# First layer's expert tiles with stationary weights, and a 128 + 64 contraction in the second attention

## The diff under test

In the first mixture the weights become the stationary side. Each row is dispatched with its last 64 values written twice (ROW0 grows from 208 to 272 values), so that two 128x128 transposes give the first 128 values, and the last 64 on both halves of the partitions. The inner layer then comes out turned, as six blocks of 128x128: six matmuls contract over 128 partitions and six over 64, alternately on the lower and the upper half of the partitions. GpSimd copies the tile's 128x768 weights and VectorE its 128x384 weights and six bias columns to fixed buffers (two of each). ScalarE applies gelu and the bias per block, straight into the operand of the output layer; the six transposes and VectorE's copy of 128x768 are gone. PSUM buffers of rows, inner layer and output are doubled. In the second attention queries, keys and values contract over 128 and 64, the 64s placed on either half of the partitions; the normalised rows get their last 64 values twice, by one more VectorE instruction each, and the output of g-2 moves ahead of the values of g+1.

```diff
+KA = 128
+KH = D - KA
+DX = D + KH
+ROW0 = DX + 2 * E0
...
+                for s in range(2):
+                    g = 2 * r + s
+                    op = pool.tensor_scalar(xr0[g % 4][0:R, D:DX], h[0:R, g, KA:D], mv0[0:R, g, 0:1], rs0[0:R, g:g + 1],
+                                            ALU.subtract, ALU.mult)
...
+            def expert_weights0(t):
+                e = pool.value_load(etab0[t:t + 1, 0:1], min_val=0, max_val=E0 - 1)
+                if t >= 2:
+                    pool.wait_ge(s_hp, t - 1)
+                pool.tensor_copy(w1s[t % 2], w1_t[:, bass.ds(e * F0, F0)]).then_inc(s_w1s, 1)
+
+            pool.wait_ge(s_tab0, TAB0)
+            pool.wait_ge(s_w1, 16 * (E0 + 2))
+            expert_weights0(0)
+            expert_weights0(1)
             for t in range(NT):
+                if t + 2 < NT:
+                    expert_weights0(t + 2)
                 pool.wait_ge(s_dst0, t + 1)
                 pool.wait_ge(s_yt0, t + 1)
                 pool.indirect_dma_start(rows_y0, bass.IndirectOffsetOnAxis(dst0[t % 4][:, :], 0),
...
             def gelu(t):
                 act.wait_ge(s_hp, t + 1)
-                if t:
-                    act.wait_ge(s_hTp, t)
-                act.activation(hg[:, :].rearrange("p (b f) -> p b f", b=2), ps[:, 1:3, 0:F0 // 2], ACT.Gelu).then_inc(s_hg, 1)
+                act.wait_ge(s_b1c, t + 1)
+                if t >= 2:
+                    act.wait_ge(s_yp, t - 1)
+                for m in range(FB0):
+                    act.activation(hT0[t % 2][:, m, :], bank[1 + 2 * (t % 2) + m % 2][:, m // 2 * TS:(m // 2 + 1) * TS], ACT.Gelu,
+                                   bias=b1c[t % 2][:, m:m + 1]).then_inc(s_hg, 1)
...
+            def tile_expert0(t):
                 e = dve.value_load(etab0[t:t + 1, 0:1], min_val=0, max_val=E0 - 1)
+                if t >= 2:
+                    dve.wait_ge(s_hg, FB0 * (t - 1))
+                dve.tensor_copy(b1c[t % 2][:, :], b1_t[:, bass.ds(e * FB0, FB0)]).then_inc(s_b1c, 1)
+                if t >= 2:
+                    dve.wait_ge(s_hp, t - 1)
+                dve.tensor_copy(w1hs[t % 2], w1h_t[:, bass.ds(e * (F0 // 2), F0 // 2)]).then_inc(s_w1hs, 1)
...
+                for m in range(FB0):
+                    pe.matmul(to(m), w1s[t % 2][:, m * 128:(m + 1) * 128], xt0[t % 2][:, 0, :], start=(m < 2), stop=False)
+                for m in range(FB0):
+                    of = slice(m % 2 * KH, (m % 2 + 1) * KH)
+                    mm = pe.matmul(to(m), w1hs[t % 2][of, m // 2 * 128:(m // 2 + 1) * 128], xt0[t % 2][of, 1, :],
+                                   start=False, stop=(m >= FB0 - 2))
                 mm.then_inc(s_hp, 1)
 
-            def turn_hidden(t):
-                pe.wait_ge(s_hg, t + 1)
-                if t:
-                    pe.wait_ge(s_hT, t)
...
-            hidden(0, experts[0])
-            for t in range(1, NT):
-                turn_hidden(t - 1)
-                hidden(t, experts[t])
+            hidden(0)
+            for t in range(NT):
+                if t + 2 < NT:
+                    rows_in(t + 2)
                 if t + 1 < NT:
-                    experts[t + 1] = expert0(t + 1)
-                    rows_in(t + 1)
-                output(t - 1, experts[t - 1])
...
+                    hidden(t + 1)
+                if t + 2 < NT:
+                    experts[t + 2] = expert0(t + 2)
+                output(t, experts[t])
...
+                for m in range(6):
+                    if p == 0 and half and m % 2 == 0:
+                        pe.wait_ge(s_qc, (1, 3, 2)[m // 2])
+                    at = (6 * half + m) * 128
+                    pe.matmul(to(m), w1qkv[:, at:at + 128], xT1[p % 2][:, 0, :], start=(m % 2 == 0), stop=False)
+                for n, m in enumerate((0, 4, 1, 5, 2, 3)):
+                    of = slice(KH, 2 * KH) if m > 3 else slice(0, KH)
+                    at = (4 * half + m % 4) * 128
+                    mm = pe.matmul(to(m), wqkh[of, at:at + 128], xT1[p % 2][of, 1, :], start=False, stop=(m % 2 == 1))
+                    if m in (1, 5, 3):
+                        mm.then_inc(s_qkp, 1)
...
+                for b in range(2):
+                    of = slice(b * KH, (b + 1) * KH)
+                    mm = pe.matmul(bank[4 + b][0:R, 0:A1 // 2], xT1[g // 2 % 2][of, 1, t], wvh[of, :], start=False, stop=True)
                 mm.then_inc(s_v1p, 1)
```

More of the change, by code:

```diff
@@ L47 @@
 NT1 = (N_IMG * TOK * K1 - E1) // TS + E1
-ROW0 = D + 2 * E0
+KA = 128
+KH = D - KA
+DX = D + KH
+ROW0 = DX + 2 * E0
 ROW1 = D + 2 * E1
@@ L61, in vit_tower @@
               wqkv, bqkv, sel_w, sel_b, temp, wo, bo,
-              rt_w, rt_b, w1, b1, w2, b2, gam, bet,
-              wqkv1, wo1,
+              rt_w, rt_b, w1, w1h, b1, w2, b2, gam, bet,
+              wqkv1, wqkh1, wvh1, wo1,
               rt1_w, rt1_b, corr, w_gu, b_gu, ws_gu, bs_gu, w_down, b_down, ws_down, bs_down,
@@ L130, in vit_tower @@
         valid = sb("valid", [128, NG])
-        xn = [sb(f"xn{s}", [128, D]) for s in range(2)]
+        xn = [sb(f"xn{s}", [128, 2 * KA]) for s in range(2)]
         xT = sb("xT", [128, 2, PH])
@@ L230, in vit_tower @@
         bet_t = sb("bet_t", [128, D])
-        w1_t = arena1[:, 0:E0 * 2 * F0].rearrange("p (e k f) -> p e k f", e=E0, k=2)
+        w1_t = arena1[:, 0:E0 * F0]
+        w1h_t = arena1[:, E0 * F0:E0 * F0 + E0 * F0 // 2]
+        w_at = E0 * F0 + E0 * F0 // 2
+        w1s = [arena1[:, w_at + n * F0:w_at + (n + 1) * F0] for n in range(2)]
+        w1hs = [arena1[:, w_at + 2 * F0 + n * F0 // 2:w_at + 2 * F0 + (n + 1) * F0 // 2] for n in range(2)]
+        assert w_at + 3 * F0 <= A1_END
+        b1_t = sb("b1_t", [128, E0 * FB0])
         at2_[0] = 0
@@ L238, in vit_tower @@
         scratch_at = at2_[0]
-        hg = part([F0])
-        hTt = part([FB0, TS])
+        hT0 = [part([FB0, TS]) for _ in range(2)]
         yt0 = [part([D]) for _ in range(4)]
-        yb0 = [part([D]) for _ in range(2)]
         assert at2_[0] <= FREE2
@@ L256, in vit_tower @@
         b2_t = arena0[:, 0:E0 * D]
-        gt0 = slots("gt0", [128, 1])
+        yb0 = [arena0[:, (E0 + n) * D:(E0 + n + 1) * D] for n in range(2)]
+        b1c = slots("b1c", [128, FB0])
+        gt0 = [sb(f"gt0_{n}", [128, 1]) for n in range(4)]
         dst0 = [sb(f"dst0_{n}", [128, 1], u32) for n in range(4)]
@@ L285, in vit_tower @@
         assert at2_[0] <= FREE2
-        w1qkv = arena2[:, FREE2:FREE2 + 6 * A1].rearrange("p (k n) -> p k n", k=2)
+        w1qkv = arena2[:, FREE2:FREE2 + 3 * A1]
+        wqkh = arena2[:, FREE2 + 3 * A1:FREE2 + 3 * A1 + 8 * 128]
+        wvh = arena2[:, FREE2 + 3 * A1 + 8 * 128:FREE2 + 3 * A1 + 8 * 128 + A1 // 2]
         wd_t = arena2[:, FREE2:FREE2 + E1 * D].rearrange("p (e d) -> p e d", e=E1)
@@ L450, in vit_tower @@
         s_hg = sem("s_hg")
-        s_hTp = sem("s_hTp")
-        s_hT = sem("s_hT")
+        s_b1c = sem("s_b1c")
+        s_w1s = sem("s_w1s")
+        s_w1hs = sem("s_w1hs")
+        s_sm1 = sem("s_sm1")
+        s_v1 = sem("s_v1")
         s_yp = sem("s_yp")
@@ L590, in _ @@
             for e in range(E0):
-                sp.dma_start(w1_t[0:HW, e, :, :], w1[e]).then_inc(s_w1, 16)
-            sp.dma_start(w1_t[HW:HW + 1, :, 1, :], b1).then_inc(s_w1, 16)
+                sp.dma_start(w1_t[:, e * F0:(e + 1) * F0], w1[e]).then_inc(s_w1, 16)
+            sp.dma_start(w1h_t[:, :], w1h).then_inc(s_w1, 16)
+            sp.dma_start(b1_t[:, :], b1).then_inc(s_w1, 16)
             sp.wait_ge(s_ct, NP)
@@ L595, in _ @@
             sp.dma_start(b2_t[:, :], b2).then_inc(s_b2, 16)
-            for t, d in ((w1qkv[0:HW, :, :], wqkv1), (wo1_t[:, :, :], wo1), (bmask[0:R, :], bmask_c)):
+            for t, d in ((w1qkv, wqkv1), (wqkh, wqkh1), (wvh, wvh1), (wo1_t[:, :, :], wo1), (bmask[0:R, :], bmask_c)):
                 sp.dma_start(t, d).then_inc(s_w4, 16)
@@ L690, in _ @@
             pool.memset(ct0[HW:HW + 1, :, 1, :], 1.0).then_inc(s_c0, 1)
-            for q in range(2):
-                pool.memset(xt0[q][HW:HW + 1, 1, :], 1.0).then_inc(s_c0, 1)
-            pool.wait_ge(s_c0, 11)
+            pool.wait_ge(s_c0, 9)
             pool.wait_ge(s_tokw, 5 * 16)
@@ L775, in choose0 @@
                                        ).then_inc(s_rp0, 1)
-            pool.wait_ge(s_c0, 12)
+            pool.wait_ge(s_c0, 10)
             for t in range(NP + 4):
@@ L964, in _ @@
         def _(act):
-            act.wait_ge(s_c0, 11)
+            act.wait_ge(s_c0, 9)
             use_tables(act, ACT.Exp, 0)
@@ L1101, in _ @@
             gated0(NT - 1)
-            act.wait_ge(s_w4, 3 * 16)
+            act.wait_ge(s_w4, 5 * 16)
             use_tables(act, ACT.Exp, 2)
@@ L1108, in rows1 @@
                     act.wait_ge(s_xT1p, NT + 2 * p + 2)
-                    act.copy(xT1[p % 2][0:HW, :, s * R:(s + 1) * R],
-                             bank[b][0:HW, s * PH:(s + 1) * PH].rearrange("p (k r) -> p k r", k=2)).then_inc(s_xT1, 1)
+                    act.copy(xT1[p % 2][:, :, s * R:(s + 1) * R],
```

(128 more changed lines are left out.)

40 lines of the change are left out of this document (16 added, 24 removed).

## What the kernel has to compute

```python
# first mixture, E = 8, K = 2, H = 768
logits = x @ router_w + router_b
topv, topi = top_k(logits, 2); w = softmax(topv)
for e in range(E):
    h = gelu(x @ w1[e] + b1[e])          # 192 -> 768
    out += (h @ w2[e] + b2[e]) * we[e]   # 768 -> 192
# second attention
qkv = einsum('bpv,havn->bhapn', x, w_qkv)          # 192 -> 3 * 12 * 64
attn = softmax(q @ k.T / sqrt(64)); out = attn @ v
out = concat_heads(out) @ w_o                      # 768 -> 192
```

## The kernel as it stood

| | us |
|---|---|
| median of three runs (1196.38 to 1198.21) | 1197.28 |
| the profiled execution, its time | 1205.07 |
| the profiled execution, its span | 1203.3 |
| TensorE busy in the span | 1053.0 |
| TensorE busy in 450 to 500 us (expert tiles of the first mixture), granted clock 1.00 | 50.00 of 50 |
| TensorE busy in 700 to 760 us (second attention), granted clock 1.00 | 59.55 of 60 |
| VectorE, ScalarE, GpSimd busy in 450 to 500 us | 17.92, 11.38, 8.71 |
| VectorE, ScalarE, GpSimd busy in 700 to 760 us | 41.65, 32.70, 31.64 |

### Profiler output for the unedited kernel

The page is one execution under the profiler, slowest core; times in us unless marked ns, Lnnn a source line. Parts: engine busy times, 40 slices in busy tenths (PEclk is TensorE's granted clock), DMA queues, the critical chain, the costliest instruction groups (busy, mean ns, idle before and its releaser), DMA issues.

```text
span 1203.3 us, 22951 instructions
## 1 busy us (share of the span) xinstructions
PE 1053.0 (88%) x6733; PEld 894.9 (74%) x6733; DVE 586.2 (49%) x2014; ACT 387.0 (32%) x1303; POOL 497.9 (41%) x829
## 2 busy tenths in 40 slices
PE   5899999998659999999389999999996453999995
PEld 2889998997438777777378888888885443888885
DVE  4244546455323333333445666776554122666658
ACT  1122332232102222222135565555553010444420
POOL 1113545554521111111232235777767564566630
PEclk9878988897569999999789999999998565999998
DMA  6131223207411111111200000420002014545546
GB/s 227 49 98 50 65 71 110 70 18 179 124 57 42 36 42 38 38 39 38 75 23 12 12 12 25 120 82 27 27 31 76 26 40 122 141 137 140 137 142 194
DMA packets 50352, 90.06 MB, mean 75 GB/s; under 512 B 12665, under 2 KB 36549, under 8 KB 49818
## 3 DMA queue, kind: packets, MB, share of 16 engines
q1 hardware_dynamic: 37368, 62.34, 18.2%
q0 software_dynamic: 12480, 24.91, 6.4%
q10 hardware_dynamic: 384, 1.34, 0.4%
HBM read 61.90 MB, written 32.01 MB: 78 GB/s over the span
## 4 chain that ended last, share of the span: by engine, by line
PE 72%; POOL 10%; DVE 6%; issue 5%; DMA 3%; ACT 2%; SPq 1%; DVEq 0%; POOLq 0%; ACTq 0%
PE ps L2084 9%; PE ps L2103 7%; PE ps L1873 7%; PE ps L2140 6%; PE ps L2343 5%; POOL rows_x L914 4%; PE ps L2358 4%; PE ps L2148 3%; PE ps L1878 3%; PE ps L2095 2%; PE ps L2183 2%; PE ps L2158 2%; POOL arena L921 2%; PE ps L2332 2%; PE ps L1989 2%
## 5 line engine op out<-in xcount | busy, mean ns | idle before, releaser
L803 POOL DMA_INDIRECT rows_y<-arena,dst x43 | 41.6, 968 | 205.8 <-ACT arena L1095 201.6
L2084 PE MATMUL ps<-arena 96*128 (+1 forms) x344 | 120.2, 492 | 0.0
L960 POOL DMA_INDIRECT rows_y<-arena,dst x87 | 84.2, 968 | 64.3 <-issue 42.0
L1135 ACT ACTIVATE arena<-arena,nmx 108x108 f32<-108x108 f32 x264 | 97.4, 372 | 9.5 <-DVE nmx L1672 9.5
L914 POOL DMA_INDIRECT rows_x<-arena,pos x88 | 88.9, 1011 | 27.6 <-issue 22.7
L2103 PE MATMUL ps<-arena 128*128 x516 | 91.0, 326 | 1.8 <-DVE arena L1526 1.8
L1513 DVE COPY arena<-ps 128x768 f32<-128x768 f32 x43 | 41.1, 957 | 99.2 <-PE ps L2095 99.2
L2084 PEld LDWEIGHTS ps<-arena 96*128 96x128 f32 (+1 forms) x344 | 62.8, 193 | 35.6 <-issue 1.8
L1873 PE MATMUL ps<-arena 126*108 126x193 f32 x352 | 85.0, 404 | 3.2 <-issue 1.8
L2103 PEld LDWEIGHTS ps<-arena 128*128 128x128 f32 x516 | 82.8, 190 | 2.3 <-issue 2.1
L1873 PEld LDWEIGHTS ps<-arena 126*108 126x108 f32 x352 | 73.4, 220 | 8.7 <-issue 6.4
(11 more groups left out here) (288 smaller groups left out, 2319.4 us busy)
## 6 DMA issues: line engine op xcount, KB each, us to landing
arena<-rows_x SPq DMA_DIRECT2D x87, 112.0 KB, 2.0
arena<-in_x SPq DMA_DIRECT2D x22, 425.2 KB
arena<-in_w SPq DMA_DIRECT2D x16, 576.0 KB, 6.1
arena<-rows_y SPq DMA_DIRECT2D x21, 324.0 KB
arena<-rows_x SPq DMA_DIRECT2D x43, 104.0 KB, 1.9
arena<-in_tok_w SPq DMA_DIRECT2D x1, 3780.0 KB
yl<-rows_y SPq DMA_DIRECT2D x21, 162.0 KB
rows_x<-in_pad_c SPq DMA_DIRECT2D x24, 112.0 KB
```

What stands on the lines that cost most here:

```text
L960: pool.indirect_dma_start(rows_y1, bass.IndirectOffsetOnAxis(dst1[t % NO][:, :], 0), yt1[t % NO][:, :], None).then_inc(s_ys[t % NO], 16)
L1135: ex = act.activation(p1[g % 2][0:R, head_at(n), :], sm[0:R, n, :], ACT.Exp, bias=nmx[g % 2][0:R, n:n + 1], accum_out=den[g % 2][0:R, head ...
L2084: mm = pe.matmul(bank[1 + b][:, 0:F0 // 2], xt0[t % 2][0:HW + k, k, :], w1_t[0:HW + k, :, :, :].rearrange("p e k f -> p (e k f)") [:, bass ...
```

## Forecast, written ahead of the run

The prediction took TensorE to bound both changed stages. From 1197 us it took 42 us for the tiles and 24 us for the attention, and added 5 us of costs: 1136 us, range 1118 to 1157.

## Measured

Faster: a run takes 3.3% less time than it did.

The changed kernel took 1159.96 us (1157.55 to 1161.39, 4 runs), the kernel before beside it 1197.74 us: a ratio of 0.967, with a 95% interval of 0.9627 to 0.9713. It is faster by some 38 us, and 24 us slower than the 1136 us predicted.

The account below looks back on a forecast made before the run.

Parts of the forecast that it names:

- TensorE sets the pace: In both changed stages, expert tiles and second attention, TensorE was taken as the limit, its rows following without a gap.
- The tile saves the transposes and overlaps the half matmuls, 0.97 us a tile, 42 us: Expert tiles: six transposes (0.66 us) go, half matmuls take 0.8 us; a tile falls from 5.42 to 4.45 us, 43 times.
- GpSimd's weight copy, 1.6 us by the division's rate, makes a tile 0.15 us longer: Expert tiles: copying 128x768 weights before the 0.97 us scatter was the reason to take 4.45 instead of 4.3 us.
- Each attention step loses 1.47 us of TensorE's work, 32 us in all: Second attention: pairing halves saves 0.78 us in queries or keys and 0.69 us in values, in each of 22 groups.
- Long chains on the other engines cost 8 us of the attention's 32: Second attention: VectorE, ScalarE and GpSimd also have long chains in a step, so 24 us of 32 us were counted.
- 5 us for first copies and wider rows: Added cost of about 5 us for the first two weight copies, wider dispatched rows and extra normalised columns.

## Review

### Why the prediction was right in its direction and wrong in its size

The main cause of the measured outcome is the expert tile: 5.42 us became 4.57 us, 36 us for 43 tiles, and a kernel with the new tiles and the old attention has a ratio of 0.9694 to the kernel before, about as good as the 0.967 of the whole change. What the prediction missed is the attention: it counted 24 us there, 32 us of TensorE's work less 8 us for long chains on the other engines, and between the first and the last scores 6.4 us remained. Of the 17.6 us that are missing about 15 us lie in the first of these terms and about 3 us in the second.

- **TensorE sets the pace.** Right for the tiles: it was busy for 50.00 of 50 us before and after. In the attention it was so before (59.55 of 60 us), but with shorter steps TensorE waited for others in places.
- **The tile saves the transposes and overlaps the half matmuls, 0.97 us a tile, 42 us.** The mechanism was right, the size a little high: 0.84 us, 36 us. With all halves on one half of the partitions the tile went from 4.57 to 5.24 us, so the overlap alone is worth 0.67 us. The Trainium skill, "TensorEngine Tiling (Array Packing)", section "Key Properties", says that different tiles of the array can load and multiply in parallel; the trace agrees, with 0.87 us for the paired halves against 1.54 us.
- **GpSimd's weight copy, 1.6 us by the division's rate, makes a tile 0.15 us longer.** Wrong in its reason. The copy takes 0.835 us and TensorE has no gap. The tile is longer than its 4.3 us because each of its two changes between full and half matmuls costs about 0.2 us, a term that the prediction put at nothing; paired half records, every 0.056 us instead of 0.07 us, give some 0.13 us back.
- **Each attention step loses 1.47 us of TensorE's work, 32 us in all.** This is the step that failed. Undisturbed steps went from 14.0 to 13.15 us, by 0.85 us, which is 17 us over 20 steps. Queries or keys fell by 0.44 us instead of 0.78 us (4.49 to 4.05) and values by 0.36 us instead of 0.69 us (2.58 to 2.22, from the start of one group of records to the start of the next). The halves do pair, but every step now has short groups of half matmuls between full ones, and the changes between them were not in the sum. In the queries or keys of the changed kernel the records, full ones and pairs of halves alike, start every 0.18 us as they did before, except at the two changes, where three intervals take 0.28, 0.29 and 0.27 us: that is 0.29 us of the 0.34 us missing. In the values the two intervals at the change to halves take 0.41 us where the pace is 0.32 us, 0.18 us of the 0.33 us missing; the rest stays open. In the expert tile, four more such changes among the same matmuls made it 0.79 us longer.
- **Long chains on the other engines cost 8 us of the attention's 32.** The size was not far off, but no mechanism stood behind it. 10.6 us went in two places, where a step and its successor took 16.99 and 14.69 us, and 16.52 and 14.95 us, instead of 13.15 us (the excess over 13.15, summed). In both TensorE waited about 2 us (2.19 and 1.97) for VectorE's copies of the turned odds (the transposed results of the softmax), which stood behind a reciprocal, which waited 5.55 and 5.31 us for a 0.31 us operation of GpSimd behind four scatters. The granted clock then fell to 0.51, the 1.2 GHz level, for some 7 us, so a wait of 2 us cost about 5 us. With GpSimd's first routing operations, that one among them, put ahead of the scatters, and no work taken away, the wait of the reciprocal fell from 5.55 to 0.88 us, the clock stayed at 1.00 from 697 to 817 us, the scores took 272.5 instead of 287.7 us, and the kernel 1136.37 us, a ratio of 0.9469. That this is close to the predicted time is chance: some 10 us of the gain lie behind the last scores, in waits of the same reciprocal that the kernel before has as well.
- **It is the order, not the sum of GpSimd's work.** Taking two of its three divisions away (3.5 us for a pair of groups) shortened its cycle for a pair only from 29.0 to 28.2 us and gave a ratio of 0.9542; the new order, with all its work, also has a cycle of 28.2 us and gave 0.9469. In the kernel before, taking the divisions away gave 0.9952: while TensorE needed 14.0 us a step, the chain was hidden just behind it.
- **5 us for first copies and wider rows.** These did not show. The first transposes of rows started at 344.8 instead of 344.6 us, and from the end of the last tile to the first scores it was between 31 and 32 us both times.

What stays open is the exact split of 38 us between the stages, since executions differ: in the kernel before and the changed one, the second step of the attention took 17.0 and 14.8 us, with records at half speed, and 11.98 us in the run with the new order. The new order was not tried in the kernel before, so how much of its gain that kernel would have had too is not shown.

### What to carry to other kernels

Half matmuls on opposite halves of the partitions overlap, but each change between full and half took about 0.2 us here: count the changes in the sum, and group the halves. Before you count a gain on the busiest engine, look in the rows for the next chain's period: here GpSimd's work for a pair of groups came round every 28 to 29 us where TensorE came to need 26 us, and a small operation stood behind four scatters on GpSimd. Put what others wait for ahead of what nobody waits for yet; here that gave a ratio of 0.9469 without an instruction more, and moving two divisions away 0.9542, with intervals that overlap a little.

### What was not expected of the hardware

- A wait of TensorE of 2.19 us was followed by a granted clock of 0.51 from 748 to 755 us; a wait of 1.60 us at 853 us of the same trace was followed by records at full speed (1.32 us for twelve transposes). In the kernel before a wait of 1.60 us, at 900 us, was followed by a granted clock of 0.50, and the twelve transposes took 2.41 us. So the length of the wait alone does not tell.
- A GpSimd copy of 128x768 fp32 took 0.835 us, while its product of 108x432 with a broadcast operand takes 0.905 us: 1.1 against 2.1 ns for each column.
- The same twelve matmuls of an inner layer took 2.3 us in two groups and 3.1 us (452.79 to 455.87) in six.
